# A state product of plain keys: one more ScalarE copy, two TensorE products in place of four, in every second tile

**Profiler page.** The page is one execution under the profiler, slowest core; times in us unless marked ns, Lnnn a source line. Parts: engine busy times, 40 slices in busy tenths (PEclk is TensorE's granted clock), DMA queues, the critical chain, the costliest instruction groups (busy, mean ns, idle before and its releaser), DMA issues. The chain is left out here.

```text
span 699.4 us, 21887 instructions
## 1 busy us (share of the span) xinstructions
PE 633.4 (91%) x6905; PEld 505.2 (72%) x6906; DVE 439.7 (63%) x1581; ACT 392.0 (56%) x970; POOL 431.8 (62%) x367
## 2 busy tenths in 40 slices
PE   1788999999999999997995789999999999999994
PEld 1667877777777777875884679777777777777773
DVE  5567888888888888986674556544444444444441
ACT  4556655544455445553442456566767676767672
POOL 4578899999999999998752000035455545545554
PEclk9999999999999999998999789999999999999998
DMA  7252211111111111000011794368887888888875
GB/s 259 61 168 62 62 55 55 54 53 61 56 49 55 51 60 55 28 34 31 33 47 37 251 294 130 93 118 134 132 134 128 129 132 131 128 129 130 132 114 68
DMA packets 88462, 68.79 MB, mean 98 GB/s; under 512 B 48562, under 2 KB 80946, under 8 KB 87860
## 3 DMA queue, kind: packets, MB, share of 16 engines
q1 hardware_dynamic: 74100, 49.36, 27.2%
q0 software_dynamic: 14304, 18.69, 17.2%
HBM read 34.91 MB, written 26.83 MB: 88 GB/s over the span
## 5 line engine op out<-in xcount | busy, mean ns | idle before, releaser
L1204 POOL DMA_INDIRECT out<-yb,xg x78 | 121.6, 1559 | 196.4 <-ACT yb L1252 192.1
L1461 PE MATMUL yD<-WFH,hs 128*128 (+1 forms) x784 | 145.1, 274 | 1.5 <-DVE hs L1331 1.0
L418 POOL TENSOR_TENSOR pout<-pin,pexp 128x2 f32<-128x2 f32 x78 | 123.9, 1599 | 24.5 <-DVE pin L747 23.8
L1461 PE MATMUL yD<-WFL,hs 128*128 (+1 forms) x392 | 107.2, 273 | 0.0
L1429 PE MATMUL uA<-WFH,xgs 128*128 x312 | 105.5, 379 | 1.1 <-DVE WFL L1350 1.1
L1461 PEld LDWEIGHTS yD<-WFH,hs 128*128 128x128 f16 x784 | 77.0, 98 | 10.2 <-issue 2.0
L467 POOL DMA_INDIRECT rows_by_expert<-xn,posi x64 | 65.3, 1021 | 22.3 <-issue 14.1
L1319 DVE TENSOR_TENSOR hk<-g,hk 128x256 f16<-128x256 f32 x78 | 33.1, 424 | 66.6 <-ACT hk L1219 66.6
L1331 DVE TENSOR_TENSOR hs<-hT,hs 128x256 f16<-128x256 f32 x78 | 33.1, 425 | 66.5 <-ACT hs L1240 65.6
L1233 ACT ACTIVATE g<-uA 128x512 f32<-128x512 f32 x78 | 46.7, 598 | 39.2 <-PE uA L1429 39.2
L655 DVE TENSOR_TENSOR sim<-bSS,c 128x512 f32<-128x512 f32 x64 | 44.2, 691 | 24.3 <-PE bR L985 20.7
(11 more groups left out here) (188 smaller groups left out, 1796.2 us busy)
## 6 DMA issues: line engine op xcount, KB each, us to landing
xg<-rows_by_expert SPq DMA_DIRECT2D x78, 129.0 KB, 2.4
stage<-wf_in SPq DMA_DIRECT2D x36, 256.0 KB, 3.5
X<-x_in SPq DMA_DIRECT2D x32, 128.0 KB, 2.2
ctxb<-ctx_in SPq DMA_DIRECT2D x32, 128.0 KB, 2.1
out<-X SPq DMA_DIRECT2D x32, 128.0 KB, 2.3
rows_by_expert<-pad_in SPq DMA_DIRECT2D x16, 129.0 KB, 2.9
rows_by_expert<-pad_in SPq DMA_DIRECT2D x1, 1806.0 KB, 8.9
hs<-hk SPq DMA_TRANSPOSE x78, 3.6
```

The source lines that it names most:

```text
L418: nc.gpsimd.tensor_tensor(pout[:, m.slot(2), a:b], pin[:, m.slot(2), a:b], pexp[:, a:b], ALU.pow).then_inc(done, 1)
L1204: pool.indirect_dma_start(out_d[:, :], bass.IndirectOffsetOnAxis(ap=xg[:, j % RX, TK:TK + 1].bitcast(I32), axis=0), yb[:, j % RY, :], None ...
L1461: z = mm(yD[p.slot(2)][:, :], st, mo, start=k == 0 and q_ == 0, stop=k == FC - 1 and q_ == 2)
```

**Timings so far.**

| | before |
|---|---|
| median of 3 runs | 700.27 us (699.42 to 700.84) |
| profiled execution, its own time | 701.2 us |
| its span | 699.4 us |
| TensorE matmul busy | 633.4 us (91%) |
| TensorE weight load busy | 505.2 us (72%) |
| VectorE busy | 439.7 us (63%) |
| GpSimd busy | 431.8 us (62%) |
| ScalarE busy | 392.0 us (56%) |

**Computes.**

```
x, ctx: (16, 256, 256); H = 16, head size 16
q = xpos(layernorm(x) @ W_Q); k = xpos_down(ctx @ W_K); v = ctx @ W_V
sim = (q k^T) * decay_mask        # gamma_h ** (n - s) for s <= n, else 0
ret = groupnorm_per_head(sim @ v)
x = x + tanh(g_xattn) * ((ret * silu(layernorm(x) @ g_w.T + g_b)) @ out_w.T + out_b)
x = x + tanh(g_ffn) * (shared(layernorm(x)) + top2_of_8_experts(layernorm(x)))
```

**Change tried.** ScalarE copies the keys of each even tile from KZ into a new buffer KP without the zeros, all 16 heads side by side. The state product reads KP and makes one product for each half in place of two. A new semaphore, k_plain, counts the copies: TensorE waits for it before the state product, and GpSimd waits for it, not for the state product, before it writes the keys of a later even tile.

```diff
+            KP = s1("KP", [P, D])
@@ GpSimd, keys of tile t
                         if t.c % 2 == 0:
-                            wait(pool, stated, t.per(2, 1, -1))
+                            wait(pool, k_plain, t.per(2, 1, -1))
                         nc.gpsimd.tensor_tensor(keys(t), heads_of(QKC[:, D:2 * D]), heads_of(swp[:, D:2 * D]), ALU.add
                                                 ).then_inc(rotated, 1)
@@ ScalarE, behind the Silu of G and ahead of the copy to rT
+                    t = tile_of(SCORE)
+                    if t is not None and t.c % 2 == 0:
+                        act.wait_ge(rotated, t.at(1, 1))
+                        wait(act, stated, t.per(2, 1))
+                        nc.scalar.activation(heads_of(KP[:, :]), keys(t), ACT.Copy).then_inc(k_plain, 1)
@@ TensorE, even tiles
                             pe.wait_ge(v_done, p.at(1, 1))
+                            pe.wait_ge(k_plain, p.per(2, 1, 1))
                             for c in range(KC):
-                                for odd in range(2):
-                                    z = mm(bSt[:, c, :], zero_slotted(p, odd)[:, P * c:P * c + P],
-                                           V[:, p.slot(4), 4 * c:4 * c + 4, 0::3, :],
-                                           start=odd == 0, stop=odd == 1)
+                                z = mm(bSt[:, c, :], KP[:, P * c:P * c + P], V[:, p.slot(4), 4 * c:4 * c + 4, 0::3, :],
+                                       start=True, stop=True)
                             z.then_inc(stated, 1)
```

More of the change, by code:

```diff
@@ L267, in build @@
             copied, masked_p = sem("copied"), sem("masked_p")
-            stated, sm_done = sem("stated"), sem("sm_done")
+            stated, sm_done, k_plain = sem("stated"), sem("sm_done"), sem("k_plain")
             pv = sem("pv")
```

**Estimate beforehand.** The prediction took TensorE and GpSimd as both nearly full in the first stage. Of 7.2 us at most it counted 0.3 us a pair for 13 of 16 pairs, 3.9 us, giving 696.3 us, range 693.6 to 699.3.

**Outcome.** Faster: a run takes 0.64% less time than it did.

The kernel with the change takes 695.49 us (median of 6 runs, 693.81 to 698.02), against 700.21 us before in the same comparison (699.42 to 700.84). The ratio is 0.9936, with a 95% interval of 0.9914 to 0.9959: faster by 0.64%, 4.5 to 4.7 us. The forecast was 696.3 us in a range of 693.6 to 699.3.

A forecast was written before the change was run, and what follows sets the result against it.

The forecast's parts named there:

- The removed work: First stage, state product of every second tile: two of four float32 products go, 0.45 us of TensorE, 16 times, 7.2 us at most.
- The copy is absorbed: ScalarE's added 128x256 copy, 0.38 us, is hidden ahead of a copy that waits 2.85 us for TensorE.
- GpSimd's new wait: GpSimd's wait on the key copies, in place of the state product, is met long before; no cost.
- The first three pairs of steps: First stage: only 13 of 16 pairs gain 0.3 us; the first ones lie under the loading of weights.
- A step with the short product: First stage: this step is only 0.21 us shorter, not 0.45, as TensorE waits for VectorE's routing chain instead.
- 0.3 us a pair of steps: First stage: the gain taken per pair of steps, for 13 of 16 pairs, 3.9 us in all.
- The 0.35 us: GpSimd's slack per pair of steps before it is the limit, from waits of (2.2 + 2.0) / 12.
- The step without the state product: First stage: the removed 0.45 us was counted only for state products, in every second tile.
- The second stage is untouched: Second stage of the kernel: the change leaves it as it was.
- The other side: GpSimd already sets the pace, or the copy delays ScalarE's output: 706 us worst, 701 mostly hidden; slower by over 0.2%: 0.04.

**Why the prediction was right, and which sizes were off.**

The change shortened the state product of every second tile from four float32 products to two and had ScalarE copy the keys for it. The forecast was 696.3 us; measured were 695.49 us against 700.21, ratio 0.9936 (0.9914 to 0.9959).

**Main cause.** The shorter state product took 0.45 us (1.06 to 0.61 us) from TensorE in every second tile, and the chain of TensorE and VectorE that set the pace of the first stage gave nearly all of it back: a steady step fell from 9.71 to 9.49 us in the mean, 0.44 us a pair. In the trace the last step of the first stage started 4.95 us sooner, since not every pair won: those that begin at 88 and 127 us gained 0.27 and 0.11 us, and the last one lost 0.16 us. With the copy alone, and the four products kept, the kernel took 699.9 us (ratio 0.9973, 0.9957 to 0.9989), and a steady step 0.05 us less than before, so the larger part belongs to the shorter product.

At 9.49 us a step the gain also met a floor: GpSimd, whose own work needs that long. Two runs show it. With 0.18 us more GpSimd work a step in the changed kernel its period rose from 9.488 to 9.667 us and the time to 700.73 us, while the same work in the kernel before cost nothing (700.89 us, ratio 1.0003). And with nearly all of the remaining product left out as well the kernel took 696.5 us, no faster, at the same GpSimd period (9.486 us). A shorter GpSimd would not have won more by itself. With half of its mask left out, 0.5 us less GpSimd work a step, the changed kernel took 695.64 us at 9.60 us a step and the kernel before 700.15 us at 9.72. Both limits lie within about 0.1 us of each other after the change, and no run lifted both at once.

**The removed work, 0.45 us in every second step, 7.2 us at most.** Right. In the start-up each step with the state product is 0.45 us shorter (9.17 to 8.72 us, then 9.30 to 8.85).

**The copy is absorbed.** Right: it took 0.42 us, not 0.38, ScalarE still waited 2.45 us behind it, and the copy alone made the kernel no slower. GpSimd's new wait cost nothing either; it had no idle time at that place before or after. That the time fell by 0.27% with the copy alone was not foreseen. Its cause stays open; what the traces show is a steady step of 9.67 in place of 9.72 us.

**The first three pairs of steps lie under the loading of weights and win nothing.** Wrong. They gave the full 0.45 us each, 1.36 us over seven steps (64.23 to 62.87).

**A step with the short product is only 0.21 us shorter than one with the long one, since TensorE waits for the routing chain.** This was misread. The window of the shorter step ran 0.24 us into the next step. Cut where the next step's transposes start, it is 9.42 us with 8.97 us busy, 0.39 us shorter than the 9.81 us of the step with the long product, so there was far less of a reason to expect only a part of the 0.45 us.

**0.3 us a pair of steps, since GpSimd has only about 0.35 us to give.** Too small: 0.44 us a pair came. As a limit GpSimd is confirmed by the added work. As the reason why only a part arrives it isn't: with half of GpSimd's mask left out there was more room, and less came, 0.24 us a pair (9.72 to 9.60 us a step). The 0.35 us itself came out by luck. It was 2.2 us of waits for the rotation products (swp) and 2.0 us for statistics over twelve pairs; but the 2.0 us were two single waits at 327 and 336 us, behind the steady steps, while gaps of 0.12 us for the rotation products, one in four steps, aren't listed. By the timeline GpSimd waited for them 0.18 us a step, 0.35 us a pair. The difference of its periods, 2 x (9.71 - 9.49) = 0.44 us a pair, is a little more, since its mask and the operation behind it overlap by 0.05 us once it no longer waits. That this is nearly the 0.45 us that TensorE gave is luck too.

**The step without the state product wins nothing.** This was implied by giving the 0.45 us to the other step, and it nearly holds: 9.42 to 9.33 us in one pair and 9.56 to 9.39 in the next, against 9.81 to 9.48 and 10.04 to 9.76 for the steps with it.

What was gained and what was given back can be told apart on VectorE. From the start of its read of the query and key projections into swp to the start of the routing chain (its operation on X) a step takes 1.89 us before and 1.64 after: 0.25 us, about TensorE's saving of 0.45 us a pair. The routing chain, the row of small operations that pick the experts, took 2.42 us before and 2.49 after, so 0.07 us went back. In the changed kernel with half the mask it took 2.57 us, and with more GpSimd work 2.63, while the other stretches stayed within 0.02 us. So the three paces, 9.53, 9.60 and 9.67 us, differ by how long the routing chain is, and that differs by where GpSimd's work stands beside it: its first scatter started 1.17, 0.70 and 1.95 us behind the chain's start, against 0.50 us in the kernel before. A later GpSimd is neither always better nor always worse, and what decides it stays open.

**The second stage is untouched.** Its code is, and its length in single executions (316.4 us before, 318.0 after) varies by as much between kernels that share it.

**The other side, 701 to 706 us.** GpSimd did come to set the pace, but only at the end of the gain, and the copy delayed nothing.

**What to carry to other kernels.**

Where several engines are over 90% busy in a loop, work taken from the one that sets the pace pays only down to the next engine's own length of a period; read that length from the timeline (busy plus issue gaps, start to start), not from the list of waits, which leaves out small gaps. To learn whether an engine is the floor, add a small known operation to it in both kernels: one for one in the period says yes, nothing says no, and this was sharper than taking work away, which also moved the two engines against each other. Check, too, that a window over a step ends where the next step starts: 0.24 us too much made one step look like a bottleneck of its own. Here less TensorE work alone and less GpSimd work alone both left the changed kernel no faster, so the next saving has to shorten both, or VectorE's routing chain; neither was tried.

**What the hardware showed.**

In the steps looked at, a small VectorE operation in SBUF took longer beside a GpSimd scatter and ended with it, within 0.04 us. After the change the second half of hot took 0.36 us, against 0.28 in the changed kernel with half the mask, and ended at 197.35 us, the scatter at 197.37. With half the mask the cast took 0.36 in place of 0.14 us and ended at 196.75, the scatter at 196.79. In the windows from 120 to 290 us the mean of that cast was 238 ns before and 154 ns after, and that of the second half of hot 251 and 349 ns, as these rows of the groups show (line, engine, operation, count, busy us, mean ns), before:

```profile
L723 DVE CAST ix<-i 128x2 f32<-128x2 uint32 x18 | 4.3, 238 | 0.0
...
L737 DVE TENSOR_SCALAR hot<-c,ix 128x8 f16<-128x8 f32 x18 | 4.5, 251 | 0.0
```

and after:

```profile
L730 DVE CAST ix<-i 128x2 f32<-128x2 uint32 x18 | 2.8, 154 | 0.0
...
L744 DVE TENSOR_SCALAR hot<-c,ix 128x8 f16<-128x8 f32 x18 | 6.3, 349 | 0.0
```

The Trainium skill, page "SBUF — State Buffer", section "SBUF: two separate sides", says that VectorE and GpSimd share a pair of ports under an exclusive lock, which concerns VectorE operations in a 2-port mode, or with two inputs in SBUF beside a GpSimd operation that reads SBUF, and that whichever comes second is blocked until the other's instruction ends. The common ends above agree with it. Not every such operation beside a scatter was held (the cast at 196.58 us wasn't), and no run here shows the mode of these operations or isolated the lock.

What the runs do show is the path by which GpSimd's length reaches TensorE. In the changed kernel no engine was listed as waiting for a GpSimd instruction from 120 to 290 us. With 0.18 us of GpSimd work added, VectorE's routing chain grew from 2.49 to 2.63 us a step, which is the whole rise of the pace from 9.53 to 9.67 us, and TensorE's waits for hot grew from 4.5 to 6.9 us. That a shared port is the means is a reading and not shown.

A GpSimd addition of 128x16 took 0.22 us, and one of 128x256 0.73 us: a small operation is far from free on an engine that is the floor.
